# Rounded copies of expert rows on ScalarE, and table building over more tiles, in a gated-attention and mixture-of-experts kernel

### What is the reference?

```python
x = inputs                                    # (32, 256, 128): 8192 tokens, D = 128
x = layernorm(x + gated_linear_attention(x))  # 16 heads, a scan over 256 positions
logits = einsum('td,ed->te', x, gate_w)       # E = 8 experts
w_topk, sel = top_k(logits, 2); w_topk = softmax(w_topk)
h = silu(einsum('td,edf->tef', x, w1))        # F = 512
y = einsum('tef,efd->ted', h, w2)
x = layernorm(x + sum of the two selected experts' y, weighted by w_topk)
```

### Which lines change?

ScalarE writes the rounded copy of the rows (`lead_rows`) of every whole tile but the first, in its order between `weigh` of tile s-2 and `silu` of tile s; VectorE waits for it, and subtracts. A new semaphore `bh_sb` counts the copies, and `bx_sb` now counts tiles. `late_table` spreads the same operations over the tiles 1 to 15, with `blocks` and `places` each cut in two, and VectorE's unrolled steps ahead of its loop go from 8 to 16.

```diff
+            def lead_rows(s, k):
+                if not has(k, 1, TILES - 1) or row_blocks(s, k) == 1:
+                    return
+                act.wait_ge(bx_ps, s.n + 1)
+                wait(act, h_ps, (s.n - 1) * 2)
+                nc.scalar.activation(xb[:, s.par, 0, :], turned_bank(s, k)[:, 0:TS], ACT.Copy).then_inc(bh_sb, 1)
+
             def bodyb(s, k):
                 weight_tanh(s, k)
                 weigh(s - 2, None if k is None else k - 2)
+                lead_rows(s + 1, None if k is None else k + 1)
                 silu(s, k)
...
-                    wait(pe, bx_sb, upto(s, k, -1))
+                    wait(pe, bx_sb, s.n - 1)
...
-                pe.wait_ge(bx_sb, upto(s, k, 1))
+                pe.wait_ge(bx_sb, s.n + 1)
...
-                v.tensor_copy(xb[:, s.par, 0, :], bank).then_inc(bx_sb, 1)
-                dve.wait_ge(bx_sb, s.n * ST + 1)
+                if k == 0:
+                    v.tensor_copy(xb[:, s.par, 0, :], bank).then_inc(bh_sb, 1)
+                dve.wait_ge(bh_sb, s.n + 1)
                 v.tensor_tensor(xb[:, s.par, 1, :], bank, xb[:, s.par, 0, :].bitcast(F32), ALU.subtract
                                 ).then_inc(bx_sb, 1)
...
                 if k == 1:
-                    blocks(cnti, TS, used)
+                    blocks(cnti, TS, used, first=True)
+                if k == 2:
+                    blocks(cnti, TS, used, first=False)
+                if k == 3:
                     lifted(used)
-                if k == 2:
+                if k == 4:
                     passed(rest)
+                if k == 5:
                     taken(now, rest)
-                if k == 3:
-                    places(FULL, rest, TS, used)
+                if k == 6:
+                    places(FULL, rest, TS)
+                if k == 7:
+                    lift_rows(FULL, rest, used)
+                if k == 8:
                     ranges(FULL, rest)
-                if k == 4:
                     link(v.tensor_tensor(used[:], used[:], now[:], ALU.add))
-                    blocks(cnth, P, used, ST)
+                if k == 9:
+                    blocks(cnth, P, used, ST, first=True)
...
-            tiles(dve, 0, 2 * RB, bodyb)
+            tiles(dve, 0, 4 * RB, bodyb)
```

More of the change, by code:

```diff
@@ L313, in build @@
         rows_in = [sem(f"rows_in{k}") for k in range(RB)]
-        bx_ps, bx_sb, bw_sb = sem("bx_ps"), sem("bx_sb"), sem("bw_sb")
+        bx_ps, bh_sb, bx_sb, bw_sb = sem("bx_ps"), sem("bh_sb"), sem("bx_sb"), sem("bw_sb")
         h_ps, h_sb, yo_ps, yo_sb = (sem(s) for s in ("h_ps", "h_sb", "yo_ps", "yo_sb"))
@@ L1143, in link, with blocks, whole_blocks @@
                 dve.wait_ge(tchain, n[0])
-            def blocks(counts, rows, gone=None, part=1):
+            def blocks(counts, rows, gone=None, part=1, first=None):
+                if first is not False:
+                    whole_blocks(counts, rows, gone, part)
+                if first is not True:
+                    block_ends(rows)
+            def whole_blocks(counts, rows, gone, part):
                 link(v.tensor_scalar(cnts[:], counts[:], rows.bit_length() - 1, None, ALU.arith_shift_right))
@@ L1151, in blocks, with block_ends @@
                                                 op0=ALU.mult, op1=ALU.add))
+            def block_ends(rows):
                 link(v.tensor_tensor_scan(tend[:], iota_e[:, 2, :], ntf[:], 0.0, ALU.mult, ALU.add))
@@ L1175, in passed, with lift_rows, places @@
                 link(v.tensor_tensor(tgs[:, 0:tiles], tge[:, 0:tiles], over_t(tstep[:]), ALU.mult))
-            def places(at, tiles, rows, gone=None):
+            def lift_rows(at, tiles, gone):
+                to = slice(at, at + tiles)
+                link(v.tensor_scalar(tfirst[:], gone[:, 0:1], float(TS), None, ALU.mult))
+                link(v.tensor_scalar(trow[:, to], trow[:, to], tfirst[:], None, ALU.add))
+            def places(at, tiles, rows):
                 to = slice(at, at + tiles)
@@ L1184, in places @@
                                             op0=ALU.mult, op1=ALU.add))
-                if gone is not None:
-                    link(v.tensor_scalar(tfirst[:], gone[:, 0:1], float(TS), None, ALU.mult))
-                    link(v.tensor_scalar(trow[:, to], trow[:, to], tfirst[:], None, ALU.add))
             def ranges(at, tiles):
@@ L1229, in late_table @@
             def late_table(k):
-                rest = WHOLE - FULL
+                rest, small = WHOLE - FULL, HALVES
                 if k == 1:
-                    blocks(cnti, TS, used)
+                    blocks(cnti, TS, used, first=True)
+                if k == 2:
+                    blocks(cnti, TS, used, first=False)
+                if k == 3:
                     lifted(used)
-                if k == 2:
+                if k == 4:
                     passed(rest)
+                if k == 5:
                     taken(now, rest)
-                if k == 3:
-                    places(FULL, rest, TS, used)
+                if k == 6:
[3 more added lines that the diff above has]
+                if k == 8:
                     ranges(FULL, rest)
-                if k == 4:
                     link(v.tensor_tensor(used[:], used[:], now[:], ALU.add))
-                    blocks(cnth, P, used, ST)
-                    lifted(used)
[L1245 to L1249, removed]
+                if k == 9:
+                    blocks(cnth, P, used, ST, first=True)
+                if k == 10:
+                    blocks(cnth, P, used, ST, first=False)
+                if k == 11:
+                    lifted(used)
+                if k == 12:
+                    passed(small)
+                if k == 13:
+                    places(WHOLE, small, P)
+                if k == 14:
+                    lift_rows(WHOLE, small, used)
+                if k == 15:
+                    ranges(WHOLE, small)
                     dve.wait_ge(table_sb, 6)
```

### Where does the old version spend its time?

One profiled execution on the slowest core, in us unless ns is written; L12 is line 12 of the kernel. 1 busy time (PEld: TensorE's weight loads), 2 busy tenths in 40 slices (PEclk: granted clock), 3 DMA queues, 4 the chain that ended last, 5 costly groups with the idle time before them and its releaser, 6 DMA issues. The chain is left out here.

```text
span 554.5 us, 13864 instructions
## 1 busy us (share of the span) xinstructions
PE 489.2 (88%) x3340; PEld 392.8 (71%) x3341; DVE 433.4 (78%) x1379; ACT 335.9 (61%) x887; POOL 283.0 (51%) x289
## 2 busy tenths in 40 slices
PE   4699999998999999847989999999999999993893
PEld 2266566665555566547989999999999999993330
DVE  1889999999999999997787777777777765552595
ACT  2557777776777777824445555555555556563387
POOL 0000665656555555556766666666666655443021
PEclk9999999999999999996999999999999999998897
DMA  8134222222222222113422222222223222222896
GB/s 275 46 92 121 75 71 78 78 77 78 76 73 77 77 77 59 53 51 119 125 78 72 77 77 79 79 77 77 78 76 85 80 59 69 50 64 75 305 352 188
DMA packets 44776, 53.71 MB, mean 97 GB/s; under 512 B 7466, under 2 KB 31277, under 8 KB 44736
## 3 DMA queue, kind: packets, MB, share of 16 engines
q1 hardware_dynamic: 36320, 36.26, 22.9%
q0 software_dynamic: 8416, 16.99, 9.5%
HBM read 26.65 MB, written 22.83 MB: 89 GB/s over the span
## 5 line engine op out<-in xcount | busy, mean ns | idle before, releaser
L459 POOL DMA_INDIRECT expert_rows<-yres,slot x128 | 133.4, 1042 | 138.8 <-issue 91.4
L474 POOL DMA_INDIRECT expert_out<-yo,fdst x135 | 141.4, 1048 | 91.9 <-ACT yo L656 68.8
L866 PE MATMUL ps<-w2s,kv 128*128 x1080 | 136.2, 278 | 0.0
L866 PEld LDWEIGHTS ps<-w2s,kv 128*128 128x128 f32 x1080 | 128.7, 194 | 1.3 <-issue 0.6
L705 PE MATMUL ps<-xs,wx 128*128 128x512 f32 x224 | 108.5, 609 | 4.1 <-DVE kv L945 2.5
L643 ACT ACTIVATE kv<-ps 128x512 f32<-128x512 f32 (+1 forms) x158 | 84.5, 536 | 25.5 <-PE ps L851 9.1
L851 PE MATMUL ps<-xb,state_r 128*128 128x256 f32 x672 | 95.8, 293 | 4.4 <-DVE state_r L1121 3.0
L656 ACT ACTIVATE yo<-ps,fw 128x128 f32<-128x128 f32 x135 | 43.6, 365 | 86.3 <-DVE fdst L1269 44.2
L851 PEld LDWEIGHTS ps<-xb,state_r 128*128 128x128 f32 x672 | 85.6, 194 | 5.5 <-issue 5.5
L743 PEld LDWEIGHTS ps<-others_c,state 128*128 128x128 f32 x512 | 60.0, 196 | 27.3 <-DVE state L963 24.5
L953 DVE TENSOR_TENSOR_SCAN state<-dec,kv 128x512 f32<-128x512 f32 x64 | 77.8, 1219 | 0.4
(11 more groups left out here) (135 smaller groups left out, 649.2 us busy)
## 6 DMA issues: line engine op xcount, KB each, us to landing
xl<-expert_rows SPq DMA_DIRECT2D x56, 131.0 KB, 2.1
xs<-x SPq DMA_DIRECT2D x16, 256.0 KB, 3.0
state<-expert_out SPq DMA_DIRECT2D x16, 256.0 KB, 4.8
w1s<-expert_out SPq DMA_DIRECT2D x16, 256.0 KB, 5.8
out<-yres SPq DMA_DIRECT2D x16, 256.0 KB, 3.8
expert_out<-yo,fdst POOLq DMA_INDIRECT x135
w1s<-w SPq DMA_DIRECT2D x1, 2048.0 KB, 10.3
ks<-ks SPq DMA_DIRECT2D x16, 128.0 KB, 2.2
```

Of the source, the lines that this page charges most:

```text
L459: pool.indirect_dma_start(out=rows, out_offset=bass.IndirectOffsetOnAxis(ap=slot[:, s % 2, m:m + 1], axis=0), in_=yres[:, s * TL + t, :], ...
L474: pool.indirect_dma_start(out=ybuf, out_offset=bass.IndirectOffsetOnAxis(ap=fdst[:, s.of(RB), t:t + 1], axis=0), in_=yo[:, s.of(RB), t, :] ...
L866: mm = nc.tensor.matmul(ps[:, 5 + s.par, t * P:(t + 1) * P], hb[:, s.par, f, t * P:(t + 1) * P], w2s[:, bass.ds(e, 1), f, :].rearrange("p ...
```

### How fast was the old version?

| | us |
|---|---|
| median of 3 runs | 557.86 (556.47 to 558.38) |
| profiled execution, its own time | 556.46 |
| profiled execution, span | 554.5 |
| TensorE busy in the span | 489.2 (88%) |
| VectorE busy in the span | 433.4 (78%) |
| ScalarE busy in the span | 335.9 (61%) |

### Faster or slower?

Run time stayed within half a per cent, down by 0.37%.

| | before | after |
|---|---|---|
| median us, 19 runs each | 556.47 | 554.56 |
| ratio after / before | | 0.9963, 95% interval 0.995 to 0.9975 |
| profiled execution, span us | 554.5 | 552.4 |
| VectorE busy us | 433.4 | 411.7 |
| ScalarE busy us | 335.9 | 345.8 |

The kernel is faster by 0.37%, about 2.1 us. The last line of the table is the distance from TensorE's first-layer weight loads of tile 3 (at 269.81 us before, at 268.08 after) to those of the last whole tile (at 451.30 and 447.31). Whole spans mix in parts that the change does not touch: in these two traces tile 3 began 1.7 us earlier after the change, and the final sum, from TensorE's first addition to the end of the span, took 2.1 us longer (41.4 us in place of 39.3).

The account below looks back on a forecast made before the run. The prediction took TensorE to set the time where the change acts: 557.9 - 3.0 recovered stalls + 0.8 longer chain = 555.7 us, 8 times in 10 between 553.0 and 559.5.

Parts of the forecast that it names:

- the three gaps: TensorE standstills among the early tiles, 0.67, 1.20 and 1.26 us, together 3.1 us, each behind a VectorE table piece.
- The recovered stalls: Early tiles on TensorE: 3.0 of the 3.1 us standing still behind VectorE's table pieces expected back.
- The longer chain through ScalarE: Copy queues behind ScalarE's weighted evictions, using up nearly all 0.57 us slack; priced 0.015 us per some 50 tiles, 0.8 us.
- That the 0.42 us which VectorE saves per tile is worth nothing by itself: VectorE on each tile: the 0.42 us saved counts for nothing by itself, since it lies off the path.
- That the pieces fall into VectorE's wait for the copy: Late tables on VectorE: each piece becomes two or three short operations, about 0.5 us, inside its wait for ScalarE's copy.
- The strongest way to the other side: Copy and hand-over to VectorE 0.1 us per tile over estimate: TensorE stalls every whole tile, 5 us lost, 559.9 us.

### Why was the prediction right in the sum, and where it missed?

The prediction gave 555.7 us against 557.9, a gain of about 2.2 us, made up of 3.0 us of recovered stalls less 0.8 us of new cost. Measured were 554.56 us, with the median of before at 556.47 over 19 runs, and a ratio of 0.9963, or 2.1 us. The two terms were each too large by about the same, and their errors cancelled: that the sum came so close is luck.

**Main cause.** VectorE's long table pieces no longer make TensorE wait for its weights, because they are now short and lie in the time in which VectorE waits for ScalarE's copy. Measured from tile 3 to the last whole tile, TensorE's stalls fell from 3.4 to 1.15 us: that stretch took 181.49 us before, 179.23 after, and 178.08 in a kernel without any stall. The difference of 2.3 us is the measured gain within its interval. The place and the engine were as predicted, VectorE's late weights behind a table piece in the early tiles. For one of the three gaps, 0.67 us, this holds only in part: the weight copy ahead of it took 0.73 us in place of 0.43 while a scatter of GpSimd ended.

**The recovered stalls: 3.0 us predicted, 2.3 us measured.** This is the term that was mis-sized. Once VectorE ran on time it met a wait that was not there before: the row weight of tile 4, a field that VectorE writes for each tile, needs a buffer that is free only when the scatter of tile 0 is back, and GpSimd was late with it. VectorE waited 1.56 us there, and TensorE 1.14 us at tile 6. Measured from the loads of tile 3, VectorE came to this place 0.7 us earlier than before the change. The rest of the wait is a scatter that was back later, 4.0 us after its start where the median is 2.3; why is not shown. With buffers of their own for the fields of tiles 4 and 5 the gap vanished, and the kernel went to 0.9947 of before (0.9925 to 0.9969).

**The longer chain through ScalarE: 0.8 us predicted, nothing measured.** The chain from ScalarE's weighted evictions over its copy of the rows to VectorE's subtraction and weights was worked out well: the subtraction began 1.03 us after the weighted evictions began (1.07 was estimated), and the weights were ready 0.16 us ahead of their loads in place of 0.57. That little slack was enough, and no run shows the cost of 0.015 us per tile that was priced in: TensorE was busy for 163.00 of 163.00 us from 284 us on.

**That the 0.42 us which VectorE saves per tile is worth nothing by itself, as it lies off the path: wrong.** It is what makes room for the table pieces. Before the change a whole tile without a piece kept VectorE for about 3.1 us, with its own gaps (300.94 to 304.04 in the trace), out of TensorE's 3.43. With the tables spread and the copy left on VectorE the kernel was slower than before, 1.0032 (1.0009 to 1.0056): tile 3 to tile 55 took 182.80 us. TensorE's stalls there came to 4.7 us, against 1.15 us with the copy moved as well; the wait for the scatter at tile 4 stands in both kernels. VectorE ran late, met GpSimd's scatters, and became slower by it. With only one scatter per whole tile the same VectorE work lost 0.1 us from tile 15 to tile 22 in place of 1.4, though in both TensorE had to wait for VectorE at tile 15, 0.36 and 0.39 us.

**That the pieces fall into VectorE's wait for the copy: right, and both parts are needed.** In a steady tile with a piece in it 0.70 us of that wait is left. With the copy moved and the tables left in long pieces the kernel took 1.007 of before (1.0044 to 1.0096). There the field wait of tile 4 (2.18 us) stood ahead of the longest piece, TensorE waited 3.0 us, its clock fell, and later every fourth tile lost 0.40 us. With the field wait taken away from that kernel, by buffers of their own for tiles 4 and 5, it came to 0.9966 (0.995 to 0.9981), with 2.3 us of stalls in place of 3.4: so much, 1.1 us, is the copy worth where the field wait does not stand in its way.

**The strongest way to the other side,** a stall of 0.1 us on every whole tile from a slower copy, did not occur in the changed kernel: the copy took 0.38 us, where 0.42 to 0.5 was estimated.

What stays open: why, with the copy moved alone, the loss came at every fourth tile and kept itself going. That it vanished when the field wait was taken away shows what set it off, and not how it repeats. The spread alone with buffers of their own for the fields of tiles 4 and 5 was not run, so how much of its 4.7 us of stalls goes back to the wait for the scatter is open. Each reading of a trace rests on one execution, and all of these kernels keep VectorE's 16 unrolled steps, so that what these do by themselves was not measured.

### What carries over to other kernels?

An engine that is busy for 78% of the span can have little to spare: add up its work per tile, with its own gaps, and compare it with the period of the engine that sets the pace; what is saved there is worth something when other work is to be fitted in. A chain may be lengthened up to its slack at no cost, but when one engine is brought on time, look for the next wait that it can meet, here one for a ring buffer freed by a late scatter. Two changes that each make a kernel slower can make it faster together, so a part is to be judged beside the part that it makes room for.

### What did the runs show of the hardware?

VectorE's copy of 128x512 weights from SBUF to SBUF takes 0.43 us. It can take longer, up to 0.73 us, where one of GpSimd's indirect scatters ends while it runs, and then it ends about 0.25 us after the scatter: with the tables spread alone a scatter ended at 320.42 and the copy at 320.67, with the copy moved alone 342.04 and 342.29, before the change 276.27 and 276.52. In the seven traces, from 262 to 455 us, a scatter ended during 40 such copies, and none of them ended sooner than 0.23 us after it. With one scatter per whole tile the same came about with no second scatter behind (324.93 and 325.18). The subtraction after it took 0.74 us in place of 0.69 where the next scatter began with it (320.70 and 320.73). Where the copy lay wholly inside one scatter it kept its 0.43 us: in the changed kernel the copy at 326.21 lies inside the scatter that runs from 325.79 to 326.77. The Trainium skill, page "SBUF — State Buffer", section "SBUF: two separate sides", says that VectorE and GpSimd share a pair of ports under an exclusive lock, held for the whole instruction, and that a fp32 copy from SBUF to SBUF on VectorE takes it. The held-up copies agree with it in kind. The copies inside a scatter do not show a lock over the whole of the scatter as the trace records it, and here the measurement decides. The runs show no port.

TensorE's granted clock fell after a stall of 3.00 us ahead of its weight loads, with the copy alone: between 282 and 288 us it was 0.72 of 2.4 GHz, so part of the stretch ran at 1.2 GHz, and the next tile came 1.6 us late. A stall of 1.14 us in the changed kernel was followed by 6 us at a granted clock of 1.00 (279.5 to 285.5).
